# Filler matmuls beside the late expert and convolution work of an LSTM chain, and the spread products moved by a step

### Which function is being tuned?

```python
def _L0_ffn_ref(x, Wr, br, ln_g, ln_b, W1, b1, W2, b2):
    ...
    xe = xn[None, :, :] * ln_g[:, None, :] + ln_b[:, None, :]
    h = jax.nn.gelu(jnp.einsum('end,edh->enh', xe, W1) + b1[:, None, :], approximate=False)
    y = jnp.einsum('enh,ehd->end', h, W2) + b2[:, None, :]
    ...
    out = (weights[:, :, None] * sel).sum(axis=1)

def _L1_conv_ref(x, w1, b1, w2, b2, w3, b3):
    ...
    def step2(A, i):
        Z = _conv(A, w2, 'SAME') + b2          # 3x3, 64 -> 16 channels, four times
        A = lax.dynamic_update_slice(A, Z, (0, 0, 0, i * EXPAND))
        return (A, None)
    ...

def _L1_ffn_ref(x, U_i, V_i, b_i, ...):
    ...
    def step(carry, xs):
        h, c = carry
        xi_t, xf_t, xg_t, xo_t = xs
        i_t = jax.nn.sigmoid(xi_t + h @ V_i)
        g_t = jnp.tanh(xg_t + h @ V_c)
        o_t = jax.nn.sigmoid(xo_t + h @ V_o)
        c_new = h * c + i_t * g_t
        h_new = o_t * jnp.tanh(c_new)
        return ((h_new, c_new), h_new)
    (_, _), hs = lax.scan(step, (h0, c0), (xi, xf, xg, xo))
```

### What was edited?

Steps with late work get fillers too, in a number and width that a new function gives for each step. The spread product of expert e moves from the step of the second up-projection to the step of the down-projection ahead of it (that of expert 0 to step 0), and ScalarE's copy of it moves along. The fillers write rows 64 to 127 of bank 1, whose rows 0 to 63 hold the output gate in every second group of 16 steps, in place of bank 7.

```diff
-                if j == 1:
-                    if e:
-                        pe.wait_ge(sem("late_sp"), e)
-                    nc.tensor.matmul(bk[:, 6, 0:256], sel[:, e * 128:(e + 1) * 128], W3[:, tokens(2 * E)], start=True,
-                                     stop=True).then_inc(sem("spread"), 1)
+            def late_spread(e):
+
+                if e:
+                    pe.wait_ge(sem("late_sp"), e)
+                nc.tensor.matmul(bk[:, 6, 0:256], sel[:, e * 128:(e + 1) * 128], W3[:, tokens(2 * E)], start=True,
+                                 stop=True).then_inc(sem("spread"), 1)
...
             def late(s):
 
                 m = s - LATE
-                if 0 <= m < 3 * E and m % 3 < 2:
+                if s == 0:
+                    late_spread(0)
+                elif m < 3 * E and m % 3 < 2:
                     late_expert(m // 3, m % 3)
-                elif 5 <= m < 3 * E + 3 and m % 3 == 2:
-                    late_down(m // 3 - 1)
+                elif m < 3 * E + 3 and m % 3 == 2:
+                    if m < 3 * E - 3:
+                        late_spread(m // 3 + 1)
+                    if m >= 5:
+                        late_down(m // 3 - 1)
...
+            def filling(s):
+
+                m = s - LATE
+                if m < 0 or s > CONV + 33:
+                    return FILL, FILL_N
+                if m < 3 * E:
+                    return (1 if m >= 5 else 4) if m % 3 == 2 else 3, 256
+                if s < BACK:
+                    return 1 if m % 3 == 2 else FILL, FILL_N
+                if s < CONV:
+                    return 2 if s in (BACK, NORM2 + 13, NORM2 + 15) else FILL, FILL_N
+                return FILL if s - CONV in (20, 26, 32) else 1, FILL_N
...
-                fills = FILL
-                if late(s) or LATE <= s <= BACK or CONV <= s < CONV + 34:
-                    fills = 0
+                late(s)
+                fills, n = filling(s)
...
                 for _ in range(fills if s + 1 < S else 0):
-                    nc.tensor.matmul(bk[0:D, 7, 0:FILL_N], idle[:, 0:D], idle[:, 128:128 + FILL_N], start=True, stop=True)
+                    nc.tensor.matmul(bk[64:128, 1, 0:n], idle[:, 0:D], idle[:, 128:128 + n], start=True, stop=True)
...
-                elif 0 <= m < 3 * E:
-                    e = m // 3
+                elif m < 3 * E - 3:
+                    e = (m + 1) // 3
+                    if e == 0:
+                        act.wait_ge(sem("t3T"), 2)
+                        to_steps(5, 1, 64)
                     act.wait_ge(sem("spread"), 2 * E + e + 1)
                     if e >= 2:
                         act.wait_ge(sem("late_hw"), e - 1)
                     nc.scalar.copy(spS[e % 2][:, :], bk[:, 6, 0:256]).then_inc(sem("late_sp"), 1)
-                elif s == 0:
-                    act.wait_ge(sem("t3T"), 2)
-                    to_steps(5, 1, 64)
```

More of the change, by code:

```diff
@@ L800, in late @@
                     ins.then_inc(sem("t3T_ps"), 1)
-                else:
-                    return False
-                return True
+            def filling(s):
[9 more added lines that the diff above has]
+                return FILL if s - CONV in (20, 26, 32) else 1, FILL_N
             for g in range(3):
```

### What did one profiled run look like?

How to read it: one execution, slowest core, us unless ns; L and a number is a source line. 1 busy time by engine, 2 the same in 40 slices (tenths; PEclk the granted TensorE clock), 3 DMA queues, 4 the chain that set the end, 5 groups by cost and what they waited for, 6 DMA issues and landing times.

```text
span 585.2 us, 10949 instructions
## 1 busy us (share of the span) xinstructions
PE 542.0 (93%) x3837; PEld 343.8 (59%) x3837; DVE 292.7 (50%) x1366; ACT 232.8 (40%) x1124; POOL 114.3 (20%) x111
## 2 busy tenths in 40 slices
PE   7899999999999998989988999998999999999996
PEld 3688888888574445755654788744444444444443
DVE  3866666666547653253346333365444444444443
ACT  2355555555326431044543333334333333333332
POOL 7277777777110000002210000000000000000000
PEclk9799999999969999975559655579999999999999
DMA  7400000000000000000000000000000000000000
GB/s 211 213 0 2 2 1 1 2 1 1 1 1 0 2 0 1 1 0 2 1 1 2 1 1 2 1 1 2 1 1 2 2 1 1 2 1 2 2 1 18
DMA packets 2873, 7.13 MB, mean 12 GB/s; under 512 B 1405, under 2 KB 1986, under 8 KB 2626
## 3 DMA queue, kind: packets, MB, share of 16 engines
q1 hardware_dynamic: 2818, 6.44, 3.3%
HBM read 6.18 MB, written 0.26 MB: 11 GB/s over the span
## 4 chain that ended last, share of the span: by engine, by line
PE 63%; DVE 18%; ACT 12%; issue 6%; DMA 0%; DVEq 0%; ACTq 0%
PE bk L701 14%; PE bk L660 8%; DVE bk L1471 7%; ACT gi L1038 6%; DVE mem L1474 5%; ACT bk L1042 5%; PE bk L348 4%; PE bk L586 3%; PE bk L711 2%; PE bk L516 2%; PE bk L604 2%; PE bk L497 2%; PE bk L475 2%; PE bk L485 2%; PE bk L400 1%
## 5 line engine op out<-in xcount | busy, mean ns | idle before, releaser
L701 PEld LDWEIGHTS bk<-mem,lvh 65*64 65x64 f32 x1536 | 95.6, 157 | 133.2 <-DVE mem L1474 123.0
L824 PE MATMUL bk<-idle 128*64 128x512 bf16 x534 | 151.5, 390 | 0.0
L701 PE MATMUL bk<-mem,lvh 65*64 65x4 f32 x1536 | 118.3, 219 | 24.3 <-DVE mem L1474 9.2
L1471 DVE TENSOR_TENSOR_SCAN bk<-gi 64x12 f32<-64x12 f32 x256 | 52.0, 203 | 122.3 <-ACT gi L1038 119.9
L1038 ACT ACTIVATE gi<-bk 128x4 f32<-128x4 f32 x256 | 44.9, 175 | 153.4 <-PE bk L701 152.5
L1474 DVE SCALAR_TENSOR_TENSOR mem<-og,bk 64x4 f32<-64x4 f32 x256 | 38.4, 150 | 53.7 <-ACT bk L1042 53.7
L824 PEld LDWEIGHTS bk<-idle 128*64 128x64 bf16 x534 | 46.1, 114 | 17.5 <-issue 1.7
L1042 ACT ACTIVATE bk<-bk 64x4 f32<-64x4 f32 x256 | 36.6, 143 | 41.3 <-DVE bk L1471 37.1
L1478 DVE SCALAR_TENSOR_TENSOR gi<-mem,bk 64x4 f32<-64x4 f32 x255 | 39.1, 153 | 8.8
L1040 ACT ACTIVATE og<-bk 64x4 f32<-64x4 f32 x256 | 42.7, 167 | 1.4
L1128 DVE TENSOR_TENSOR mem<-mem,bk 128x256 f32<-128x256 f32 x64 | 27.0, 421 | 17.2 <-PE bk L393 11.4
(11 more groups left out here) (320 smaller groups left out, 816.5 us busy)
## 6 DMA issues: line engine op xcount, KB each, us to landing
cw<-in_cw SPq DMA_DIRECT2D x1, 3456.0 KB, 11.2
w<-in_w SPq DMA_DIRECT2D x1, 520.0 KB
mem<-in_memw SPq DMA_DIRECT2D x1, 512.0 KB, 3.6
w<-in_w SPq DMA_DIRECT2D x1, 512.0 KB
xm<-in_xm SPq DMA_DIRECT2D x1, 256.0 KB, 2.7
xs<-in_x SPq DMA_DIRECT2D x1, 256.0 KB, 4.0
out<-xs SPq DMA_DIRECT2D x1, 256.0 KB, 2.0
consts<-in_consts SPq DMA_DIRECT2D x1, 134.0 KB, 2.6
```

What stands on the lines that cost most here:

```text
L701: return nc.tensor.matmul(bk[row:row + D, 2 * (s // CH % 2) + k, c:c + B], lvh[:, g, :], hist[:, s, :], start=False, stop=True, skip_group ...
L824: nc.tensor.matmul(bk[0:D, 7, 0:FILL_N], idle[:, 0:D], idle[:, 128:128 + FILL_N], start=True, stop=True)
L1471: nc.vector.tensor_tensor_scan(c_t.rearrange("p b k -> p (b k)"), gi[0:D, 0:3 * B], gi[D:2 * D, 2:2 + 3 * B], 0.0, ALU.mult, ALU.add).then ...
```

### How fast was the old version?

| | before |
|---|---|
| time, median of 2 runs | 581.89 us (580.89 to 582.89) |
| the profiled execution's own time | 586.96 us |
| its span | 585.2 us |
| mean granted TensorE clock | 0.885 |
| TensorE matmul busy | 542.0 us (93%) |
| TensorE weight loads busy | 343.8 us (59%) |
| VectorE busy | 292.7 us (50%) |
| ScalarE busy | 232.8 us (40%) |
| GpSimd busy | 114.3 us (20%) |

### Faster or slower?

The edit saved 3.1% of the run time.

| | before | after |
|---|---|---|
| time, median | 580.77 us (10 runs, 580.44 to 587.14) | 564.35 us (11 runs, 560.86 to 570.75) |
| the profiled execution's own time, its span | 586.96, 585.2 us | 560.86, 559.0 us |
| mean granted TensorE clock | 0.885 | 0.987 |

The ratio is 0.969, with a 95% interval of 0.965 to 0.974: faster. The profiled executions lie further apart than the medians (26.1 against 16.4 us). 5.3 us of that lies ahead of the LSTM, where the diff edits nothing: the scan of step 0 starts at 254.88 us before and at 249.56 us after. Only stretches inside the LSTM are compared from here on.

The account below looks back on a forecast made before the run. It took TensorE at 1.2 GHz to set the pace beside late work. Savings of 13 us (convolution), 7 (experts) and 2 (steps 25 to 33), taken as 21, gave 582 - 21 = 561, set at 563 us, range 553 to 588.

Parts of the forecast that it names:

- The cause: LSTM steps beside late expert and convolution work: TensorE sets the pace at 1.2 GHz; fillers would keep it at 2.4 GHz.
- The sum: Whole kernel: the savings of the LSTM stages with late work, taken as 582 - 21 = 561 us, then set at 563.
- The 2 us kept in reserve for the convolution: Forecast raised from 561 to 563 us for single-tap convolution steps and steps whose only filler gives way to the input product.
- The convolution, 13 us: Steps 47 to 87: at 2.4 GHz about 1.2 us a step, 40 x 1.2 = 48 us, saving 13 us.
- the fall at steps 44 to 46: Just ahead of the convolution: the clock fell after these steps, two without fillers (0.70 at 324 to 326 us).
- The experts, 7 us: Steps 1 to 25: fillers hold the clock, 8 x (3 x 1.2 + 0.7) = 34 us, saving 7 us.
- the other cost that the prediction named: Expert steps: every third scan takes 0.83 us beside GpSimd's product, against 0.18 to 0.19; expected to remain.
- worth little by itself: Expert steps: moving the spread evens out the three steps of a round, with little gain alone; no size given.
- Steps 25 to 33, 2 us: LSTM steps after the first 25: they also leave the low clock, saving some 2 us.
- held a smaller risk: LSTM fillers writing the bank that ScalarE reads: a smaller risk of loss, with no size or separate chance given.

### Why was the prediction right, and where it was not?

The prediction was 563 us (553 to 588) and the kernel took 564.35, against 580.77 before.

**The cause.** The prediction said that TensorE sets the pace beside the late work because it runs at 1.2 GHz there, and that fillers would keep it at 2.4 GHz. This is the main cause of the outcome: in the steps of the convolution the granted clock went from 0.50 to 1.00, and steps 47 to 87 from 62.0 to 46.5 us. With the changed kernel's fillers taken out of the convolution alone, the clock fell to 0.50 there again and 12.0 us were gone (58.5 against 46.5 us for steps 47 to 87); with the experts' fillers alone taken out it was 0.50 from about step 4 on and steps 1 to 25 took 9.1 us more. With the spread moved and no new fillers the kernel took 583.57 us, ratio 1.002 to before.

The page "TensorE: Matmul & The Clock Gate" of the Trainium skill (section "The HAM clock gate") has the same two levels, 1.2 and 2.4 GHz, and calls the lower one the idle state. The levels agree with the trace; "idle" does not describe what the profile shows here, where the clock fell while TensorE was shown busy for 3.72 of 4 us. Busy time of matmuls is modelled, so this does not say how much of the engine worked.

**The sum.** Its terms were 13 us for the convolution, 7 for steps 1 to 25 and 2 for steps 25 to 33. They add up to 22, not to the 21 that was taken, and the first is 62.0 - 48 = 14 by its own working. Measured were 15.4, 4.2 and 2.1 us, and 0.9 lost in steps that the sum left out: 20.9 us. So the total came out close because what was sized too small in one stage and too large in the others cancelled, which is luck. The 2 us kept in reserve for the convolution were not needed there; they are matched by the medians, which differ by 4.5 us less than the traced stages (16.4 against 20.9).

**The convolution, 13 us.** Steps 47 to 87 took 46.5 in place of 62.0 us, a gain of 15.4. The mechanism was right and the step was sized a little high: 1.2 us was assumed, and 1.14 was measured in each step from 46 to 83, the length of a step without late work. So two taps, the recurrence and one filler of 512 columns fit behind the chain of the other engines. Single-tap steps and steps whose only filler gives way to an input product, for which two microseconds were kept in reserve, cost nothing: the clock stayed at 1.00 in the convolution in every traced kernel that had these fillers.

**Why the clock fell.** The prediction put the fall at steps 44 to 46, two of which had no filler. With those steps filled and the convolution bare, the clock still fell, about when step 52 began. The bare steps had brought the fall forward by some five steps, at a price of about 2.7 us. The convolution's own steps did not hold the clock, and filling the gap in front alone would have brought little.

**The experts, 7 us.** Steps 1 to 25 gained only 4.2 us. The fillers did their part, and what was sized wrong is the other cost that the prediction named: VectorE's scan stands still while GpSimd's product of 1.26 us (an expert's hidden values times its spread routing weights, once in a round of three steps) runs; such a scan is called stopped here. The prediction took a round of three steps as 3 x 1.2 + 0.7 = 4.3 us, with the stop as it was before (0.83 - 0.19 us). A round took 4.60 us, because the scan took 1.14 us, a stop of 0.95. Eight rounds of 0.30 us are 2.4 of the 2.8 us that are missing.

Most of the longer stop comes from the move of the spread, which was held to be "worth little by itself". With the move, GpSimd's product no longer waits for the copy of the spread. It starts one step earlier in the round and 0.16 us ahead of that step's scan; before, it started 0.48 us ahead of the next step's. With the new fillers and the spread in its old step, the scan took 0.96 to 0.97 us, a round 4.41, and steps 1 to 33 took 45.5 us in place of 46.3; a dip of the clock in steps 27 to 30 of that trace hides some 0.7 us more. So with the fillers the move cost about 1 us, 0.8 as measured and 1.5 by the rounds. The words "worth little" held for its size and not for its sign. At the low clock it cost more: 3.6 us for steps 1 to 33 (56.2 against 52.6).

That the product's start is what counts was shown by one more wait. When the product had to wait until a scan was done, the next stopped scan took 0.53 us, steps 1 to 25 took 30.7 us in place of 36.9, and the kernel 556.61 us (ratio 0.958).

The Trainium skill, "SBUF — State Buffer", section "SBUF: two separate sides", states that a VectorE operation with two inputs in SBUF and a GpSimd operation that reads SBUF exclude each other for a whole instruction. The traces agree: the scan has both inputs in SBUF and ended 0.04 to 0.06 us behind the product's end wherever it was stopped; the operations of VectorE that have one input in PSUM kept their 0.15 us inside the product.

**Steps 25 to 33, 2 us.** The gain of 2.1 us agrees with the forecast, but the clock is only about half of it: with the spread moved, these steps took 10.3 us without the experts' fillers and 9.3 with them. Some 0.6 us of the rest is the stopped scan of step 25, which the move carried across the border into the stage ahead.

**What was not in the sum.** Fillers behind transposes that wait for a normalized input run late, into the next recurrent products: step 45 took 1.57 us in place of 1.22 and step 101 took 1.73 in place of 1.14, 0.9 us lost in all. Fillers in the bank that ScalarE reads, held a smaller risk, showed no cost: the last 153 steps took 174.92 us before and after, and the tanh of the output gate 167 and 166 ns.

**Medians and traces.** The profiled LSTM stretches differ by 20.9 us and the medians by 16.4. The changed kernel's times spread from 560.86 to 570.75 us while its mean granted clock went from 0.990 down to 0.960, so some executions lose clock that the profiled one, at 560.86 us and 0.987, did not. In the profiled one it dipped to 0.50 for about 3 us at the last expert. Where the longer ones lose it was not traced and stays open.

### What carries over to other kernels?

When a chain of small dependent steps shares TensorE with background work, read the granted clock by stage before the busy shares: a TensorE that is shown busy all the time at 0.50 may have room for more work, not less, and dummy matmuls can shorten the step (steps 47 to 87 from 58.5 to 46.5 us here, with one of 512 columns in most steps). Then look at what else the same step waits for: here a GpSimd product of 1.27 us that started 0.02 us before a scan on the chain, both reading SBUF, made that scan take 1.29 us in place of 0.19. One more wait, which starts the product just behind a scan, was worth 6 us. Moving an input earlier can start such an operation at the worst moment.

### What did the runs show of the hardware that was not expected?

- The clock fell in the convolution without fillers though TensorE was shown busy 3.72 of 4 us. With fillers of 512 columns in 29 of the 34 steps (mostly one; in the other five the only filler gave way to an input product) it stayed at 1.00 throughout; with fillers of 64 columns in the same places it fell as with none (58.7 and 58.5 us for steps 47 to 87).
- A stopped scan ended 0.04 to 0.06 us behind the end of GpSimd's product in all of these kernels, whatever its own start: 0.53, 0.83, 0.96, 1.14 and 1.29 us for an operation of 0.19. What is left of it when the product ends is less than its own 0.19 us. One scan that began only 0.07 us before the product's end took its usual 0.19 us.
- Matmuls into rows 64 to 127 of a PSUM bank, while ScalarE read rows 0 to 63 of it, showed no cost: 17.12 us before and after for the 15 steps from 128 to 143, in which the output gate lies in that bank.
